# A four-layer graph network on one core: the last layer's adjacency chain projected before the wide gather

## Chip, cores and metric

The kernel runs on one core of a Trainium2 chip. The metric is the time of one execution in microseconds (us) on the device. One execution was also profiled; times in the text count from its first instruction.

## The reference

The reference applies four graph layers to 1354 rows of 256 features with a dense-stored adjacency matrix `adj`. Each layer works on `h = relu(layernorm(x))` and adds its result to `x`. The change lies in the last layer, called L3 in the code:

```python
S = adj + eye(n)
Rf = S / S.sum(1, keepdims=True)       # rows scaled by the row sums
Rb = S / S.sum(0)[:, None]             # rows scaled by the column sums
Xf = Xb = Xa = X; Z = 0
for s in range(2):
    A = adj_from_feats(Xa, W1, W2, W3)  # top-p attention, below
    Xf = Rf @ Xf;  Xb = Rb @ Xb;  Xa = A @ Xa
    Z = Z + (Xf @ U1[s] + Xb @ U2[s] + Xa @ U3[s])
out = layernorm(X + Z) * gamma + beta
```

`adj_from_feats` takes scores `Q W2 K^T` (1354 by 1354), sorts each row, keeps the largest entries until their softmax mass reaches 0.9, with the tie rule of a stable sort, and renormalizes. The kernel finds each row's limit without sorting.

## The kernel before, in words

Rows are worked on in `NT` = 11 tiles of 128. Each engine has its own program, written out in order, and the engines meet only at semaphores. An engine does its instructions in that order: TensorE (`pe`), VectorE (`dve`), ScalarE (`act`), GpSimd (`pool`, which stages query tiles for the scores) and SyncE (`sp`, which issues the loads).

The layer L3 has two steps, A0 and A1. Each goes through these stages:

- **Scores** (`scores_a`, lines 865 to 873): six matmuls per tile into one of two groups of banks, `SC` and `TP`. In A0 VectorE takes the eight largest of 16 parts of a row (`top_parts`, 1355 to 1363), in A1 the row's maximum (`top_a`, 1353). ScalarE then writes `exp` of the bank into `E` (`exp_a`, 605), and only that frees the bank for the score after next.
- **Search** (`search`, 1389 to 1444): the row limit is found bit by bit. In A0 VectorE does this on 128 candidates a row. In A1 each of eight turns passes over whole rows of `E`: VectorE takes seven tiles (1420), ScalarE counts the other four with a Relu and a Sign pass each (`coarse`, 618). Each turn ends when VectorE has ScalarE's counts (1428), and the next turn's counts need the new candidate (`cand_ready`, 1413).
- **Look below** (`look_below`, 1464 to 1503): two passes of VectorE per tile bring the eight largest entries below the limit.
- **First flag** (`raised_flag(0, ...)`, 1517 to 1525): VectorE asks through a tiny matmul on TensorE (`raised`, 986 to 990) whether any row is unsettled. If none is, the rows are kept by a simple comparison (`keep_e`). If one is, `settle_ties` (1544 to 1609) looks below a second time, marks equal entries (seven tiles on VectorE at 1563, four on ScalarE at 709 and 712, both after `set_limit`), raises a second flag, and `keep_untied` drops surplus ties tile by tile.
- **Last loop** of the step: keep a tile, turn it on TensorE, copy it, gather `A @ Xa` (841), read it out (1633 to 1639). In A1 the final layernorm and the output follow.

Beside this runs the **adjacency chain** on TensorE and ScalarE, which makes `Xf` and `Xb`. Before, `gather_s` (953 to 957) makes `S h` for a tile; ScalarE scales it twice (`scale_s`, 642 and 643) into `FG`, `rrow` and `rcol` being one over the row and column sums. Six tiles are done in A0 ahead of the first flag, five in A1 ahead of the wide gathers. `gather_t` (959 to 965) then makes `S FG`, 512 wide, into one of five banks; ScalarE scales it (`scale_t`, 650 and 651); `turn_t` turns both orders' rows (973); ScalarE copies them (`copy_t`, 660); `project_t` (976 to 984) multiplies by the four matrices of `U` in `UW` and adds `Y`; ScalarE writes `Y` (`out_t`, 667). In ScalarE's program the scalings stand between turns of `coarse`, and the copies stand ahead of its part of the ties. The strips of `adj` are loaded by SP, two buffers, each load waiting for the gather that used the buffer (350).

## Time and profile before

| | us |
|---|---|
| median of three runs (1090.9 to 1098.43) | 1096.87 |
| the profiled execution's own time | 1093.42 |
| its span, first to last instruction | 1091.4 |
| TensorE busy, share of the span | 929.3 (85%) |
| VectorE busy | 716.4 (66%) |
| ScalarE busy | 451.7 (41%) |

The shares are means over many stages with different limits. A timeline row gives start, duration, engine, line, operation, output from input, count and, in brackets, the idle time of the engine before it and what ended it. fp32 matmuls show as several passes. Step A0 of L3 begins at about 546 us, step A1 at 730.

### The profile page before, as it was taken

How to read it: one execution, taken by the hardware profiler on the slowest of the kernel's cores; microseconds unless marked ns; L12 is line 12 of the kernel's file. 1: busy time of each engine (PE TensorE's matmuls, PEld its weight loads, DVE VectorE, ACT ScalarE, POOL GpSimd, SP SyncE). 2: the span in 40 equal slices, each digit the busy share in tenths (PEclk: the TensorE clock that was granted, in tenths of full speed). 3: DMA queues.
4: the chain of work that ended last, by engine and by line, in shares of the span. 5: the costliest groups of instructions: out<-in, count | busy, mean ns of one | idle time of the engine just before them, and what ended most of it. 6: DMA issues, size and time to landing. Idle time of an engine off the chain costs nothing. (4 is left out here: it accounts for less than half of the span.)

```text
span 1091.4 us, 13928 instructions
## 1 busy us (share of the span) xinstructions
PE 929.3 (85%) x4777; PEld 769.2 (70%) x4777; DVE 716.4 (66%) x1518; ACT 451.7 (41%) x798; POOL 38.8 (4%) x101
## 2 busy tenths in 40 slices
PE   4998999959899888998767899786999899853885
PEld 3787888849799887998645798674844455643774
DVE  4644468874466645777477833246989996947996
ACT  3203754525333242332543254235989711244333
POOL 0000000000000000000013000001000000000000
PEclk9998999989999989999766999897999999995998
DMA  8100000000000000000020200020322200000001
GB/s 332 61 1 1 24 1 1 1 0 2 1 1 0 20 1 1 1 0 3 11 53 27 80 1 0 20 78 15 107 79 72 61 27 27 0 1 1 1 0 51
DMA packets 41809, 31.64 MB, mean 29 GB/s; under 512 B 3154, under 2 KB 39708, under 8 KB 41756
## 3 DMA queue, kind: packets, MB, share of 16 engines
q1 hardware_dynamic: 41756, 30.97, 9.2%
q8 instruction: 29, 0.48, 0.2%
q14 instruction: 24, 0.20, 0.1%
HBM read 29.58 MB, written 1.39 MB: 28 GB/s over the span
## 5 line engine op out<-in xcount | busy, mean ns | idle before, releaser
L618 ACT ACTIVATE act_out<-e_rows,small 128x1354 f32<-128x1354 f32 x64 | 90.2, 1415 | 7.9 <-DVE small L1413 7.9
L811 PE MATMUL out<-feat,adj_t 128*128 128x256 f32 (+1 forms) x374 | 84.2, 385 | 1.5 <-DVE x_rows L1159 1.5
L811 PEld LDWEIGHTS out<-feat,adj_t 128*128 128x128 f32 x374 | 71.7, 192 | 12.8 <-DVE x_rows L1159 1.9
L964 PE MATMUL scores<-feat_fb,adj_strip 128*128 128x512 f32 x154 | 67.3, 593 | 0.9 <-ACT feat_fb L643 0.9
L1128 DVE TENSOR_TENSOR strip_lo_buf<-tmp,strip_hi_buf 128x1408 fp32r<-128x1408 f32 x22 | 35.8, 1626 | 33.8 <-ACT strip_hi_buf L496 33.8
L841 PE MATMUL out<-u_rows_a,adj_strip 128*128 128x256 f32 x242 | 55.6, 388 | 0.0
L964 PEld LDWEIGHTS scores<-feat_fb,adj_strip 128*128 128x128 f32 x154 | 29.1, 190 | 36.4 <-issue 34.9
L841 PE MATMUL out<-h_rows,adj_strip 128*128 128x256 f32 x242 | 53.9, 379 | 0.0
L1420 DVE SCALAR_TENSOR_TENSOR tmp<-e_rows,small 128x1354 f32<-128x1354 f32 x32 | 52.0, 1625 | 0.0
L841 PEld LDWEIGHTS out<-u_rows_a,adj_strip 128*128 128x128 f32 x242 | 46.5, 196 | 6.2
L635 ACT ACTIVATE e_strip<-e_rows,small 128x1354 f32 (+1 forms) x22 | 31.3, 1421 | 45.8 <-DVE kept_tile L1689 20.6
L841 PEld LDWEIGHTS out<-h_rows,adj_strip 128*128 128x128 f32 x242 | 45.2, 190 | 5.7
L503 ACT ACTIVATE y_rows<-scores,small 128x1354 f32<-128x1354 f32 x12 | 16.7, 1395 | 64.2 <-DVE small L1305 64.2
L982 PE MATMUL turned_ps<-u_weights,u_turned_fb 128*128 128x256 f32 x176 | 41.0, 387 | 1.5 <-ACT u_turned_fb L660 1.5
L830 PE MATMUL out<-feat,y_rows 128*128 128x257 f32 x176 | 39.6, 380 | 1.6 <-DVE u_rows_l L1243 1.6
L667 ACT ACTIVATE y_rows<-turned_ps 128x256 f32<-128x256 f32 x11 | 4.2, 383 | 85.6 <-PE turned_ps L984 85.6
L803 PE MATMUL out<-feat_hi,strip_hi_buf 128*128 128x256 f32 x242 | 35.2, 295 | 4.6 <-issue 4.6
L1420 DVE SCALAR_TENSOR_TENSOR kept_tile<-e_rows,small 128x1354 f32<-128x1354 f32 x24 | 39.0, 1626 | 0.0
L964 PE MATMUL turned_ps<-feat_fb,adj_strip 128*128 128x512 f32 x88 | 38.4, 592 | 0.0
L830 PEld LDWEIGHTS out<-feat,y_rows 128*128 128x128 f32 x176 | 33.2, 189 | 6.9 <-issue 2.0
L541 ACT ACTIVATE y_rows<-s_left,vab 128x128 f32<-128x128 f32 x88 | 26.5, 388 | 27.8 <-PE out L830 27.2
L982 PEld LDWEIGHTS turned_ps<-u_weights,u_turned_fb 128*128 128x128 f32 x176 | 33.4, 195 | 6.1 <-ACT u_turned_fb L660 1.9
(371 smaller groups left out, 2241.7 us busy)
## 6 DMA issues: line engine op xcount, KB each, us to landing
adj_strip<-in_adjT SPq DMA_DIRECT2D x22, 704.0 KB, 4.7
adj_t<-in_adjT SPq DMA_DIRECT2D x11, 704.0 KB, 12.5
x_rows<-in_x SPq DMA_DIRECT2D x2, 512.0 KB, 4.0
tmp<-in_L_gnn_W_stack SPq DMA_DIRECT2D x2, 512.0 KB, 3.7
u_weights<-in_L_gnn_U SPq DMA_DIRECT2D x4, 256.0 KB, 3.4
out_rows<-y_rows SPq DMA_DIRECT2D x2, 512.0 KB
tmp<-in_L_gnn_U SPq DMA_DIRECT2D x2, 256.0 KB, 2.8
x_rows<-in_x SPq DMA_DIRECT2D x1, 384.0 KB, 5.3
```

What stands on the lines that cost most here:

```text
L503: act.activation(expt[b][:, 0:N], [SC, TP][b][:, 0:N], ACT.Exp, bias=nmax[:, bass.ds(t, 1)], accum_out=zsum[:, bass.ds(t, 1)]).then_inc(ex ...
L541: ins = act.activation(z[:, j, :], SLB[:, cols(t)], ACT.Identity, bias=vab[:, j, 2:3])
L618: act.activation(ACT_OUT[:, k % 2, :], E[:, t, :], [ACT.Relu, ACT.Sign][k % 2], bias=nudged[:, t:t + 1], accum_out=[relu_sum, sign_sum][k ...
L635: act.activation(tie_row[1], E[:, bass.ds(t, 1), :], ACT.Identity, bias=lifted[:, bass.ds(t, 1)], scale=LIFT).then_inc(row_diff, 1)
L803: ins = pe.matmul(OUT[b][:, c0:c0 + n], left[:, b, j, :], right[:, j, 0:n], start=(m == 0 and j == 0), stop=(m == 2 and j == NT - 1))
L811: ins = pe.matmul(bank[:, 0:n], AT[:, j, cols(t)], features[:, j, 0:n], start=(j == 0), stop=(j == NT - 1))
L830: ins = pe.matmul(OUT[1][:, 0:D + 1], jrows(l1_strip[t % 3])[:, j, :], F2[:, j, 0:D + 1], start=(j == 0), stop=(j == NT - 1))
L841: ins = pe.matmul(OUT[b][:, 0:D], ADJ[:, b, j, :], rows[:, j, :], start=(j == 0), stop=(j == NT - 1))
L964: pe.matmul(t_bank(t), ADJ[:, (NT + t) % 2, j, :], FG[:, j, :], start=(j == 0), stop=False)
L982: pe.matmul(t_z, UT[:, t % 2, KB * c + k, :], UW[:, k, c * D:(c + 1) * D], start=(c == 0 and k == 0), stop=False)
L1128: return dve.tensor_tensor(dst, src, hi.bitcast(F32), ALU.subtract)
L1420: last = counted(dve.scalar_tensor_tensor(out=out_t, in0=row_t, scalar=cand[:, t:t + 1], in1=row_t, op0=ALU.is_ge, op1=ALU.mult, accum_out ...
```

## The change

Where the second order was `(S (S h)) U`, the chain now forms `S ((S h) U)`, with the scalings in their places. `gather_s_part` makes `S h` unscaled; ScalarE copies it (`copy_s`), TensorE turns it (`turn_s`), ScalarE copies that (`turned_s`), TensorE multiplies by the second step's two matrices (`project_s`), and ScalarE scales the product into `FG` (`scale_g`). `gather_t` adds the first step's product of the same turned rows to the wide gather in one bank, and VectorE scales the two halves and adds them to `Y` (`finish_t`): five tiles after the search, three after the first look, three after the second. `scale_t`, `turn_t`, `copy_t`, `project_t` and `out_t` go.

Two first-order gathers are cut into blocks and stand between A0's scores; three more follow them, with projections of five tiles, and six tiles are left for A1. `U` is loaded twice, since its tile shares memory with weights of the projection between the steps. In A1 VectorE writes the negated scores to `E` while it takes the maximum, ScalarE's exponential works on `E`, and a bank is free once VectorE has read it (`scores_a` takes that semaphore as `read`). ScalarE does all first-order steps of A1 ahead of its first count; the first two turns of the search have eight tiles on VectorE, the other six seven. A1 raises no first flag and always settles ties; its last loop no longer waits for `t_done`. Removed bodies and lines without weight here are cut, and eight leading blanks.

```diff
@@ -30,17 +30,16 @@
 COARSE_BITS = {"A0": 5, "A1": 8}
-ACT_TILES = 4
+SEARCH_A1 = [(2, NT - 3), (6, NT - 4)]
 T_BANKS = 5
...
 TIES_DVE = {"A0": NT, "A1": NT - 4}
-S_FIRST = 6
-T_AMID = 6
+S_FIRST = 5
+S_AHEAD = 2
 PARTS = 16
...
 NCAND = 8 * PARTS
-DVE_TILES = NT - ACT_TILES
 PJ = {name: NT * k for k, name in enumerate(["L0", "L1", "L2a", "L2b", "L3q", "L3a"])}
...
@@ -290,16 +290,21 @@
     return pbank[r // 2][2]
-def s_half(t):
-    bank = pbank[0][t // 2] if t < 6 else TP[:, (t // 2 - 3) * BANK:(t // 2 - 2) * BANK]
-    return bank[:, (t % 2) * D:(t % 2 + 1) * D]
+def s_bank(t):
+    return (OUT if t < S_AHEAD else pbank[0])[t % 2]
+def g_bank(t):
+    return [SC[:, 2 * BANK:], TP[:, 0:BANK]][t % 2]
+def s_turned_rows(t):
+    return FT_A[:, t, :, :] if t < S_FIRST else FT_B[:, t - S_FIRST, :, :]
 def t_bank(t):
...
     return [SC, TP][k // 3][:, (k % 3) * BANK:(k % 3 + 1) * BANK]
-t_z, flag_out = TP[:, 2 * BANK:2 * BANK + D], TP[0:1, 2 * BANK + D:2 * BANK + D + 3]
+flag_out = TP[0:1, 2 * BANK:2 * BANK + 3]
 def cols(t):
     return bass.ds(t * P, P)
@@ -355,6 +360,8 @@
         for c, u in enumerate([u1[0], u2[0], u1[1], u2[1]]):
             sp.dma_start(UW[:, :, c * D:(c + 1) * D], w_rows(u)).then_inc(ld_u, 16)
+    sp.wait_ge(projected, PJ["L2b"] + NT)
+    u_weights()
     sp.wait_ge(projected, PJ["L3q"] + NT)
@@ -606,18 +613,26 @@
                            accum_out=zsum[:, bass.ds(t, 1)]).then_inc(exped, 1)
         return step
-    def coarse(name, first=0, last=None):
...
+    def exp_staged(t, b):
+        wait(act, maxed, SCO["A1"] + t + 1)
+        act.activation(E[:, bass.ds(t, 1), :], E[:, bass.ds(t, 1), :], ACT.Exp, bias=nmax[:, bass.ds(t, 1)],
+                       scale=-1.0, accum_out=zsum[:, bass.ds(t, 1)]).then_inc(exped, 1)
+    def coarse(turn0, turns, own, step0):
+        n = 2 * (NT - own)
+        with act.Fori(0, turns, 1) as i:
+            act.wait_ge(cand_ready, i + (turn0 + 1))
+            for k in range(n):
+                t = own + k // 2
                 if k >= 2:
-                    act.wait_ge(act_step, i * (2 * ACT_TILES) + (k - 1))
+                    act.wait_ge(act_step, i * n + (step0 + k - 1))
                 act.activation(ACT_OUT[:, k % 2, :], E[:, t, :],
...
                                accum_out=[relu_sum, sign_sum][k % 2][:, t:t + 1]).then_inc(act_step, 1)
+        act.wait_ge(act_step, step0 + n * turns)
+        return turn0 + turns, step0 + n * turns
     def strip_of_turned(name):
         def step(t, b):
@@ -636,35 +651,35 @@
                            scale=LIFT).then_inc(row_diff, 1)
         return step
-    def scale_s(t):
...
+    def copy_s(t):
+        act.wait_ge(s_gathered, t + 1)
         if t >= 2:
-            act.wait_ge(t_turned, t - 1)
...
+            act.wait_ge(s_turned, t - 1)
+        act.activation(FR[:, t % 2, :], s_bank(t)[:, 0:D], ACT.Copy).then_inc(s_scaled, 1)
+    def turned_s(t):
+        act.wait_ge(s_turned, t + 1)
+        act.activation(s_turned_rows(t), OUT[t % 2][:, 0:D].rearrange("p (k i) -> p k i", k=KB),
+                       ACT.Copy).then_inc(s_copied, 1)
+    def scale_g(t):
+        act.wait_ge(s_product, t + 1)
+        act.activation(FG[:, t, 0:D], g_bank(t)[:, 0:D], ACT.Copy, scale=rrow[:, t:t + 1])
+        act.activation(FG[:, t, D:2 * D], g_bank(t)[:, D:2 * D], ACT.Copy,
+                       scale=rcol[:, t:t + 1]).then_inc(g_made, 1)
+    def first_order(t0, t1):
+        copy_s(t0)
+        for t in range(t0, t1):
+            if t + 1 < t1:
+                copy_s(t + 1)
+            turned_s(t)
+            if t > t0:
+                scale_g(t - 1)
+        scale_g(t1 - 1)
     def exp_cand(t, b):
...
@@ -684,23 +698,11 @@
         turned_part(lambda c, n: TQH[:, :, bass.ds(c, n)], 1))
-    pipeline(act, (0, exp_a(SCO["A1"])))
...
+    pipeline(act, (0, exp_staged))
+    first_order(S_FIRST, NT)
+    ended = (0, 0)
+    for turns, own in SEARCH_A1:
+        ended = coarse(ended[0], turns, own, ended[1])
     act.wait_ge(projected, PJ["L3a"] + NT)
...
@@ -950,38 +952,51 @@
         pipeline(pe, (0, scores_l2(SCO[name], MSK[name])), (1, turn_l2(SCO[name])), (2, gather(name, one)))
-    def gather_s(t):
...
+    def gather_s_part(t, j0, j1):
+        if j0 == 0:
+            pe.wait_ge(ld_strip[t % 2], 16 * (t // 2 + 1))
+            if t >= S_AHEAD + 2:
+                pe.wait_ge(s_scaled, t - 1)
+        for j in range(j0, min(j1, NT)):
+            pe.matmul(s_bank(t)[:, 0:D], ADJ[:, t % 2, j, :], H[:, j, :], start=(j == 0), stop=False)
+        if j1 > NT:
+            pe.matmul(s_bank(t)[:, 0:D], ident[:, :], H[:, t, :], start=False, stop=True).then_inc(s_gathered, 1)
+    def turn_s(t):
+        pe.wait_ge(s_scaled, t + 1)
+        if t >= 2:
+            pe.wait_ge(s_copied, t - 1)
+        for k in range(KB):
+            ins = pe.transpose(OUT[t % 2][:, k * P:(k + 1) * P], FR[:, t % 2, k * P:(k + 1) * P], ident[:, :])
+        ins.then_inc(s_turned, 1)
+    def project_s(t):
+        pe.wait_ge(s_copied, t + 1)
+        if t >= 2:
+            pe.wait_ge(g_made, t - 1)
+        for k in range(KB):
+            ins = pe.matmul(g_bank(t), s_turned_rows(t)[:, k, :], UW[:, k, 2 * D:4 * D], start=(k == 0),
+                            stop=(k == KB - 1))
+        ins.then_inc(s_product, 1)
+    def first_order(t0, t1, ahead):
+        for t in range(t0 + ahead, t0 + 2):
+            gather_s_part(t, 0, NT + 1)
+        for t in range(t0, t1):
+            turn_s(t)
+            if t + 2 < t1:
+                gather_s_part(t + 2, 0, NT + 1)
+            project_s(t)
     def gather_t(t):
...
         if t >= T_BANKS:
-            pe.wait_ge(t_scaled, t - T_BANKS + 1)
+            pe.wait_ge(t_done, t - T_BANKS + 1)
+        for k in range(KB):
+            pe.matmul(t_bank(t), s_turned_rows(t)[:, k, :], UW[:, k, 0:2 * D], start=(k == 0), stop=False)
         for j in range(NT):
-            pe.matmul(t_bank(t), ADJ[:, (NT + t) % 2, j, :], FG[:, j, :], start=(j == 0), stop=False)
+            pe.matmul(t_bank(t), ADJ[:, (NT + t) % 2, j, :], FG[:, j, :], start=False, stop=False)
         pe.matmul(t_bank(t), ident[:, :], FG[:, t, :], start=False, stop=True).then_inc(t_gathered, 1)
...
     def raised(name, k):
         pe.wait_ge(flag_ready, 2 * (name == "A1") + k + 1)
@@ -1005,37 +1020,31 @@
         pe.wait_ge(proj_hi, PJ[pj] + NT)
-        pipeline(pe, (0, scores_a(SCO[name])))
-        pe.wait_ge(exped, SCO[name] + NT)
+        score_read = exped if name == "A0" else maxed
+        score = scores_a(SCO[name], score_read)
         if name == "A0":
             pe.wait_ge(h_rows, 2 * NT)
-            for t in range(S_FIRST):
-                gather_s(t)
+            blocks = [(t, j) for t in range(S_AHEAD) for j in range(NT + 1)]
+            for t in range(NT):
+                score(t, t % 2)
+                share = [len(blocks) * (t + k) // NT for k in range(2)]
+                for ahead, j in blocks[share[0]:share[1]]:
+                    gather_s_part(ahead, j, j + 1 if j < NT else NT + 1)
+            pe.wait_ge(score_read, SCO[name] + NT)
+            pe.wait_ge(ld_u, 16 * 4)
+            first_order(0, S_FIRST, S_AHEAD)
             raised(name, 0)
             raised(name, 1)
-            pe.wait_ge(s_scaled, S_FIRST)
+            pe.wait_ge(g_made, S_FIRST)
         else:
-            for t in range(S_FIRST, NT):
-                gather_s(t)
-            pe.wait_ge(s_scaled, NT)
-            for t in range(T_BANKS):
+            pipeline(pe, (0, score))
+            pe.wait_ge(score_read, SCO[name] + NT)
+            pe.wait_ge(ld_u, 16 * 8)
+            first_order(S_FIRST, NT, 0)
+            pe.wait_ge(g_made, NT)
+            for t in range(NT):
                 gather_t(t)
-            turn_t(0)
...
+            raised(name, 0)
         pipeline(pe, (0, turn_a(name)), (1, gather_whole(name)))
@@ -1350,7 +1359,8 @@
             wait(dve, scored, SCO[name] + t + 1)
-            dve.tensor_reduce(one(nmax, t), [SC, TP][b][:, 0:N], AX.X, ALU.max, negate=True).then_inc(maxed, 1)
+            dve.tensor_scalar(E[:, bass.ds(t, 1), :], [SC, TP][b][:, 0:N], -1.0, None, ALU.mult, ALU.min,
+                              accum_out=one(nmax, t)).then_inc(maxed, 1)
         def top_parts(t, b):
@@ -1386,12 +1396,31 @@
             return RC[:, t, :], cand_out[:, t, :], False
-        def search(s, turns, base, own, tile=whole_row):
+        def finish_t(t0, t1):
+            for t in range(t0, t1):
+                dve.wait_ge(t_gathered, t + 1)
+                dve.scalar_tensor_tensor(out=Y[:, t, :], in0=t_bank(t)[:, 0:D], scalar=rrow[:, t:t + 1],
+                                         in1=Y[:, t, :], op0=ALU.mult, op1=ALU.add).then_inc(t_half, 1)
+            for t in range(t0, t1):
+                dve.wait_ge(t_half, t + 1)
+                dve.scalar_tensor_tensor(out=Y[:, t, :], in0=t_bank(t)[:, D:2 * D], scalar=rcol[:, t:t + 1],
+                                         in1=Y[:, t, :], op0=ALU.mult, op1=ALU.add).then_inc(t_done, 1)
+        def search(s, segments, base, tile=whole_row):
             dve.memset(cut.bitcast(U32), BASE_BITS).then_inc(s, 1)
...
             dve.wait_ge(s, base + 2)
+            count, act_count = 2, 0
+            for turns, own in segments:
+                count += search_part(s, turns, base + count, own, tile, act_count)
+                act_count += turns * 2 * (NT - own)
+            return count
+        def search_part(s, turns, base, own, tile, act_count):
             steps = own + (7 if own < NT else 5)
             def search_turn(i):
...
@@ -1441,13 +1470,15 @@
                 search_turn(turns - 1)
-            return 2 + steps * turns
+            return steps * turns
         if name == "A0":
-            seq[0] += search(dve_seq, COARSE_BITS[name], seq[0], NT, cand_row)
+            seq[0] += search(dve_seq, [(COARSE_BITS[name], NT)], seq[0], cand_row)
         else:
-            seq[0] += search(dve_seq, COARSE_BITS[name], seq[0], DVE_TILES)
+            seq[0] += search(dve_seq, SEARCH_A1, seq[0])
+        if name == "A1":
+            finish_t(0, T_BANKS)
         then(dve.tensor_single_scalar(upper.bitcast(U32), cut.bitcast(U32),
@@ -1532,10 +1563,11 @@
             seq[0] = look_below(dve_seq, seq[0])
+            finish_t(T_BANKS, T_BANKS + 3)
         then(dve.tensor_tensor(open_, short, over, ALU.max))
...
             then(dve.tensor_tensor(open_, open_, miss, ALU.max))
-        unsettled = raised_flag(0, open_, then)
+            unsettled = raised_flag(0, open_, then)
         def set_limit():
@@ -1546,6 +1578,8 @@
             m2 = look_below(m, m1)
+            if name == "A1":
+                finish_t(T_BANKS + 3, NT)
             m3 = mass_above(m, m2, above)
...
@@ -1689,18 +1722,21 @@
             dve.scalar_tensor_tensor(out=kept_t[b][:, 0:N], in0=tie_row[1], scalar=1.0, in1=E[:, t, :],
                                      op0=ALU.is_ge, op1=ALU.mult, accum_out=one(zkept, t)).then_inc(kept, 1)
-        with dve.If(unsettled < 1):
...
+        def keep_untied_rows():
             settle_ties()
...
             pipeline(dve, (0, keep_untied), (2, read(GA[name], read_a)), *ends, peel=NT)
+        if name == "A1":
+            keep_untied_rows()
+        else:
+            with dve.If(unsettled < 1):
+                set_limit()
+                mark(flag_ready)
+                mark(flag_read)
+                pipeline(dve, (0, keep_e), (2, read(GA[name], read_a)), *ends, peel=NT)
+            with dve.If(unsettled >= 1):
+                keep_untied_rows()
         dve.wait_ge(gather_read, GA[name] + NT)
...
             dve.wait_ge(y_from_h, 1)
```

## Rows read from the trace of the kernel before

**Rows 1.** Waits of VectorE, 729 to 991 us: waiter, releaser, total us, times, longest.
```profile
DVE small L1573 <- ACT is_tie L712: 17.1, 1, 17.1
...
DVE small L1428 <- ACT act_out L618: 6.1, 8, 2.0
```

**Rows 2.** Timeline of ScalarE, second scores to ties.
```profile
759.76 1.39 ACT L605 ACTIVATE e_rows<-scores,small 128x1354 f32 x1 [0.65 <-DVE small L1353]
...
789.87 0.47 ACT L642 ACTIVATE feat_fb<-turned_ps,small 128x256 f32<-128x256 f32 x1 [1.30 <-PE turned_ps L957]
...
790.59 1.42 ACT L618 ACTIVATE act_out<-e_rows,small 128x1354 f32<-128x1354 f32 x1
...
974.10 1.41 ACT L709 ACTIVATE e_strip<-e_rows,small 128x1354 f32<-128x1354 f32 x1
...
984.28 1.33 ACT L712 ACTIVATE is_tie<-e_strip 128x1354 uint8<-128x1354 f32 x1
```

**Rows 3.** Timeline of VectorE from the end of the search to the ties.
```profile
868.21 0.17 DVE L1451 TENSOR_SCALAR small<-small 128x11 uint32<-128x11 uint32 x1 [0.21 <-DVE small L1437]
...
906.29 0.17 DVE L1535 TENSOR_TENSOR small<-small 128x11 f32<-128x11 f32 x1
...
916.95 0.25 DVE L1507 TENSOR_TENSOR top<-run,small 128x88 f32<-128x88 f32 x1 [1.35 <-issue]
...
985.80 1.20 DVE L1573 TENSOR_TENSOR small<-small 128x11 f32<-128x11 f32 x6 [17.07 <-ACT is_tie L712]
```

**Rows 4.** Timeline of VectorE, last second score and two turns of the search.
```profile
757.95 1.57 DVE L1353 TENSOR_REDUCE small<-scores 128x1354 f32 x1 [0.55 <-PE scores L871]
...
803.00 0.17 DVE L1409 TENSOR_TENSOR small<-small 128x11 uint32<-128x11 uint32 x1
...
803.28 1.62 DVE L1420 SCALAR_TENSOR_TENSOR tmp<-e_rows,small 128x1354 f32<-128x1354 f32 x1
...
829.10 0.17 DVE L1409 TENSOR_TENSOR small<-small 128x11 uint32<-128x11 uint32 x1
```

**Rows 5.** Timeline of VectorE, first scores and first flag.
```profile
570.26 2.54 DVE L1359 MAX8 u_rows_a<-scores 128x8 f32<-128x85 f32 x16 [1.15 <-PE scores L871]
...
577.45 2.54 DVE L1359 MAX8 u_rows_a<-scores 128x8 f32<-128x85 f32 x16 [1.16 <-PE scores L871]
...
620.80 0.06 DVE L1105 MEMSET ticks<- 128x1 f32 x1
```

**Rows 6.** Busy time of each engine, first and second scores; PEclk is the granted clock.
```profile
546.20:589.10 42.90, 26.58 (x67) 18.79 (x66) 30.16 (x188) 21.84 (x46) 13.89 (x20) 0.60 0.13 34
...
729.90:761.20 31.30, 20.02 (x66) 14.96 (x66) 17.16 (x11) 16.23 (x22) 5.21 (x18) 0.81 0.26 77
```

**Rows 7.** Timeline of TensorE, second scores and adjacency chain.
```profile
729.94 0.50 PE L870 MATMUL scores<-qk_t_hi,aq_hi_lo 128*128 128x512 f32 x1 [1.60 <-DVE y_rows L1714]
...
731.28 0.40 PE L870 MATMUL turned_ps<-qk_t_hi,aq_hi_lo 128*128 128x512 f32 x1
...
761.29 7.38 PE L956 MATMUL turned_ps<-h_rows,adj_strip 128*128 128x256 f32 x22 [3.49 <-ACT e_rows L605]
...
768.94 4.91 PE L956 MATMUL turned_ps<-h_rows,adj_strip 128*128 128x256 f32 x22
...
774.12 4.91 PE L956 MATMUL turned_ps<-h_rows,adj_strip 128*128 128x256 f32 x22
...
811.46 9.60 PE L964 MATMUL scores<-feat_fb,adj_strip 128*128 128x512 f32 x22
...
821.76 9.60 PE L964 MATMUL turned_ps<-feat_fb,adj_strip 128*128 128x512 f32 x22
...
842.36 0.60 PE L973 MATMUL out<-ident,feat_fb 128*128 128x128 f32 x4
```

**Rows 8.** The page's DMA issues: count, KB each, median us to landing.
```profile
adj_strip<-in_adjT SPq DMA_DIRECT2D x22, 704.0 KB, 4.7
```

**Rows 9.** Groups of VectorE by line, last loop: busy us, mean ns.
```profile
L1637 DVE SCALAR_TENSOR_TENSOR y_rows<-out,small,y_rows 128x256 f32<-128x256 f32 x11 | 5.3, 484 | 0.4
```

## What I expect of the change

> **What bounds the kernel now.** I read the chain of waits first. It ends in the last loop, which VectorE fills tile by tile and which the diff leaves alone but for one wait. So the question is when that loop can start, about 990 us into the span. Going back from there I read VectorE's waits by releaser. One wait of 17.1 us stands out: VectorE has marked its seven tiles of ties and waits for ScalarE's four [rows 1]. The timeline of ScalarE shows why: its tie pass starts only at 974.10 and runs to 985.6 [rows 2], since it first copies for the adjacency chain on TensorE. The timeline of VectorE shows a second gap: the first look ends at 906.29, the second begins at 916.95 [rows 3]; between them lies the flag, for which TensorE has to finish a gather that is in its queue. That VectorE reaches line 1573 at all says that the second step settles ties in this run already, so "always" adds no work.
>
> The search before that (to 868.21, [rows 3]) is shared: a turn takes 13.05 us, half of 829.10 less 803.00 [rows 4], with seven tiles on VectorE and eight counts of 1.42 us on ScalarE [rows 2]. Each turn ends with VectorE waiting for ScalarE's counts, 6.1 us in eight turns [rows 1]. The reader should note 789.87: a scaling of the chain stands ahead of the third turn's counts, waits 1.30 us for TensorE, and the counts begin at 790.59 only [rows 2].
>
> **The change, part by part.** I sum against the profiled execution, 1093.42 us (span 1091.4 and 2.0 around it); the median shown, 1096.87, is 3.4 above it.
>
> *First scores and first flag.* Two gathers of 24 blocks move in between the eleven scores. A bank now goes round score, VectorE, ScalarE in 7.19 us for two tiles [rows 5], at a granted clock of 0.60 (0.5 is 1.2 GHz, 1.0 is 2.4) [rows 6]. A score took 1.34 us at full clock [rows 7], some 2.4 at half. With the blocks (2.2 per tile, 0.95 us at full clock) TensorE has no long gaps, so I expect the full clock: a round is 1.35, 2.75 and 1.55 with three handoffs of 0.1, so 5.95 for two tiles. Over eight tiles that is 5 us less. Against it, the blocks of the first tile stand ahead of the second score and wait for the first strip, 4.7 us from its issue [rows 8]: 1.5 us lost. I take 3.5 off; at half clock it would be 4 on. Behind the scores TensorE has three gathers, five turns and five projections, some 27 us against VectorE's 32 to the flag; it no longer makes the flag wait (0.8 us after 620.80, [rows 5]). In sum **4.3 off**, between 6 off and 4 on. The weights' extra load stands on SP ahead of the strips, long before either is needed: nothing, and 2 us of issue if that cover were gone. The last gathers of that stage and the loop behind it are unchanged.
>
> *Second scores.* VectorE copies the negated scores out and takes the maximum in one pass, which frees the bank; the exponential follows from the copy. No row shows that pass; between the 1.57 us of the present reduction from the same bank [rows 4] and the 1.62 of a pass that writes a tile [rows 4] I take 1.62. A bank's round is 1.35, 1.62 and handoffs of 0.3, so 1.65 us per tile: with the first pass 1.5 after the scores' start at 729.94 [rows 7] the last ends at 749.6 and the last exponential (1.39, [rows 2]) at 751.2, not 761.15: 9.9 earlier. With scores at half clock it is 1 to 3 earlier.
>
> *The search.* Here lies the cost. ScalarE now does the whole first-order work of tiles 5 to 10 ahead of its first count, and that work is TensorE's: six gathers of 5.18 (774.12 less 768.94), six projections of four passes at 0.43 (a wide gather is 24 passes in 10.30, from 811.46 to 821.76), turns of at most 0.3 (four transposes in 0.60) [rows 7], the last two copies and scalings in the open, 2 us, and 1 us for a clock that starts low. That is 45.7 us from 749.7, so ScalarE is free at 795.4. VectorE has its eight tiles of the first turn at 765 and waits 39 us. Then six counts (8.5 us) and the end of the turn: 805.2. The second turn has eight passes of 1.62 or less and the same handoffs, 14.3: 819.4. Six turns as now: 78.3. The search ends at 897.8, not 868.2: **29.6 on** with the 9.9 included, between 27 and 40.
>
> The Trainium skill, "TensorE: Matmul & The Clock Gate", section on architectural detail, calls the queues of ScalarE and VectorE strict FIFO. By that the counts wait for all of the first-order work, as 789.87 shows in small; were they let past it, the sum would be that of the first rival below.
>
> *Finishing on VectorE.* Twenty-two operations of 256 elements from a bank take the place of ScalarE's scalings, copies and outputs and of TensorE's second projection. The row nearest is line 1637, 484 ns [rows 9]: **10.6 on**, all on the path, since VectorE is the bound there; less where they overlap, 8 at the least.
>
> "VectorE: DVE Perf Modes" of the Trainium skill, section on the TRN2 errata, gives 120 cycles and one per element from PSUM. An estimate from it is 392 ns, 8.6 us for the 22, and the sum would be 2 lower. Line 1637, at 484 ns, does not agree.
>
> *TensorE's wide gathers.* Each grows by four passes, to 12.0 us, and the second turning and projection go. Five fit in the banks and are done by 856; the sixth waits for VectorE to finish the first tile after the search, and behind it stand the other gathers, the flag and the last loop's turns. From 901 three more take 36 us and a cold start some 2.5 (the first gather after the idle 3.49 took 7.65 until the next, not 5.18, [rows 7]): 939.4. VectorE needs them after its first look, which took 38.1 (868.21 to 906.29, [rows 3]), at 940.7. So nothing, with 1.3 us to spare; at most 6 on. The last three have longer.
>
> *Flag and ties.* No first flag: 916.95 less 906.29 [rows 3] but for 0.2, **10.4 off**. ScalarE has nothing ahead of its ties, so its 11.5 us run beside VectorE's seven passes of up to 1.62: of 17.1 us some 0.9 stay, **16.2 off**. What is late next is VectorE itself, from 795 to the end.
>
> Sum: 29.6 and 10.6, less 4.3, 10.4 and 16.2, is **9.3 on**: 1102.7 against the profiled execution, 1106.2 against the median. I say 1105.
>
> **The rivals.** *Counts are not held up.* If ScalarE's first counts came out between its first-order steps, the search would end 9.9 earlier and not 29.6 later: 1093.4 less 30 is 1063, some 1067 against the median. It decides from where ScalarE is free 20 us sooner, before 775; six tiles would then cost 4.2 us each, less than one gather. Against it: 789.87 and the order in the diff. For it: no row shows the new order at work. A change that did not do what it says would be this one too.
>
> *A low clock in both score stages.* They stand at 0.60 and 0.81 now [rows 6]. A score and its blocks at half clock are 4.3 us per tile against 3.6, and in the second step 2.5 per tile against 1.65: up to 8 and 9 on, of which I count 10 together: 1115. Against it: TensorE would then have no gap at all.
>
> *TensorE becomes the bound in the wide gathers*, by a slower restart than 2.5 us or a bank freed later. The spare is 1.3 us, and three finishing stages hang on it: 5 on, 1110.
>
> **How the numbers follow.** Forecast 0.63 (its own range 1099 to 1112), first rival 0.09, low clock 0.15, wide gathers 0.13. A measurement of this kernel tells about 1%, 11 us, from no change: the bounds are 1086 and 1107.8. Of the forecast 0.20 lies above, of the third rival 0.08, all of the second: slower 0.43. Faster is the first rival, 0.09. The rest, 0.48, is within. The range 1095 to 1116 leaves out the first rival and the upper part of the second.
>
> **What would show it.** Second scores one tile per 1.65 us; one wait of VectorE for ScalarE's counts of about 39 us in the first turn; no wait for ties above 2 us and no second look delayed; TensorE idle for some 45 us while the search runs; line 1573 some 13 us later counted from the second scores' start. The prediction is wrong if ScalarE counts before 780, if the two score stages run at half clock, or if VectorE waits for a wide gather.

## The result, and the profile after

The changed kernel takes 1099.35 us (median of 16 runs, 1097.21 to 1104.79), the kernel before 1092.84 (16 runs, 1090.77 to 1098.43): the ratio is 1.006, with a 95% interval of 1.0042 to 1.0079. The profiled execution took 1098.81 us (span 1097.0), 5.6 more in its span than the one of before (1091.4). The time lies in the range, below the point of 1105.

VectorE's waits come first again, 740 to 1000 us (waiter, releaser, total us, times, longest), the view of [rows 1]:

```profile
DVE small L1457 <- ACT act_out L631: 41.6, 7, 38.5
...
DVE small L1607 <- ACT is_tie L714: 1.0, 1, 1.0
DVE y_rows L1403 <- DVE small L1466: 0.6, 1, 0.6
```

The wait of 17.1 us for ScalarE's ties [rows 1] is down to 1.0, and a wait of 38.5 us for ScalarE's counts stands in the list instead. No wait for a wide gather is in it. The timeline of ScalarE shows what is done in those 38.5 us [rows 2]:

```profile
745.19 1.43 ACT L619 ACTIVATE e_rows<-e_rows,small  x1 [0.24 <-DVE e_rows L1362]
...
750.49 0.38 ACT L659 ACTIVATE s_rows<-scores 128x256 f32<-128x256 f32 x1 [3.78 <-PE scores L963]
755.67 0.38 ACT L659 ACTIVATE s_rows<-scores 128x256 f32<-128x256 f32 x1 [4.80 <-PE scores L963]
...
789.86 0.47 ACT L671 ACTIVATE feat_fb<-scores,small 128x256 f32<-128x256 f32 x1
790.22 1.42 ACT L631 ACTIVATE act_out<-e_rows,small 128x1354 f32<-128x1354 f32 x1
```

From its last exponential to its first count it is mostly idle; it waits for TensorE, tile by tile, with the counts behind it in its queue. VectorE's timeline, from the second scores to the ties [rows 3, 4]:

```profile
740.02 1.57 DVE L1362 TENSOR_SCALAR_CACHE_REDUCE e_rows<-scores 128x1354 f32 x1 [0.15 <-PE scores L873]
...
743.37 1.57 DVE L1362 TENSOR_SCALAR_CACHE_REDUCE e_rows<-scores 128x1354 f32 x1 [0.17 <-PE scores L873]
...
798.79 0.16 DVE L1457 SCALAR_TENSOR_TENSOR small<-small 128x3 f32<-128x3 f32 x1 [38.54 <-ACT act_out L631]
...
799.80 0.17 DVE L1438 TENSOR_TENSOR small<-small 128x11 uint32<-128x11 uint32 x1
...
891.31 0.17 DVE L1466 TENSOR_TENSOR small<-small 128x11 f32<-128x11 f32 x1
892.06 1.27 DVE L1403 SCALAR_TENSOR_TENSOR y_rows<-scores,small,y_rows 128x256 f32<-128x256 f32 x3 [0.58 <-DVE small L1466]
...
895.98 0.16 DVE L1482 TENSOR_SCALAR small<-small 128x11 uint32<-128x11 uint32 x1
...
934.05 1.27 DVE L1403 SCALAR_TENSOR_TENSOR y_rows<-scores,small,y_rows 128x256 f32<-128x256 f32 x3
935.24 1.26 DVE L1407 SCALAR_TENSOR_TENSOR y_rows<-scores,small,y_rows 128x256 f32<-128x256 f32 x3
936.41 0.16 DVE L1567 TENSOR_TENSOR small<-small 128x11 f32<-128x11 f32 x1
936.61 0.25 DVE L1538 TENSOR_TENSOR top<-run,small 128x88 f32<-128x88 f32 x1
...
991.78 0.58 DVE L1607 TENSOR_TENSOR small<-small 128x11 f32<-128x11 f32 x3 [1.04 <-ACT is_tie L714]
```

The two passes at 740.02 and 743.37, two tiles apart, are one bank's round: 3.35 us, 1.68 per tile. The second look begins 0.20 us behind 936.41, where 10.66 lay between the same operations before (906.29 and 916.95, [rows 3]). Ten finishing operations take the 3.92 us from 892.06 to 895.98, six the 2.36 us from 934.05 to 936.41.

TensorE as the finishing stages begin (compare [rows 7]):

```profile
894.64 3.48 PE L996 MATMUL scores<-u_weights,s_turned_b 128*128 128x512 f32 x4 [43.91 <-DVE y_rows L1407]
897.96 9.61 PE L998 MATMUL scores<-feat_fb,adj_strip 128*128 128x512 f32 x22
...
908.26 1.88 PE L996 MATMUL scores<-u_weights,s_turned_b 128*128 128x512 f32 x4
...
931.43 1.02 PE L999 MATMUL scores<-feat_fb,ident 128*128 128x512 f32 x2
932.29 1.88 PE L996 MATMUL turned_ps<-u_weights,s_turned_b 128*128 128x512 f32 x4
```

The eighth gather ends at 932.45 (931.43 and 1.02), VectorE arrives at 934.05: 1.6 us to spare.

The first scores, on VectorE and by the busy times of the stretch (us, PE, PEld, DVE, ACT, POOL, then the granted clock); the second scores are the second stretch [rows 5, 6]:

```profile
562.18 2.54 DVE L1369 MAX8 u_rows_a<-scores 128x8 f32<-128x85 f32 x16
...
568.31 2.53 DVE L1369 MAX8 u_rows_a<-scores 128x8 f32<-128x85 f32 x16
```

```profile
544.60:587.50 42.90, 30.35 (x123) 23.14 (x123) 31.98 (x201) 23.16 (x50) 13.91 (x20) 0.92 0.25 68
725.20:746.60 21.40, 17.73 (x73) 12.98 (x74) 17.25 (x22) 16.56 (x22) 5.22 (x18) 1.00 0.39 114
```

Two tiles take 6.13 us, not 7.19 [rows 5], and both stretches run near or at full clock, not at 0.60 and 0.81 [rows 6].

### The profile page after: what moved, and what is told of

Same layout as the page of the kernel before. It is cut to its first block and busy times, and to the rows that moved or that the text cites. A ratio compares the mean times of both kernels' runs of the same rounds, so it can differ in the third digit from the quotient of the medians.

```text
span 1097.0 us, 13540 instructions
## 1 busy us (share of the span) xinstructions
PE 900.4 (82%) x4599; PEld 728.9 (66%) x4599; DVE 727.3 (66%) x1551; ACT 431.5 (39%) x757; POOL 38.8 (4%) x101
## 5 line engine op out<-in xcount | busy, mean ns | idle before, releaser
L631 ACT ACTIVATE act_out<-e_rows,small 128x1354 f32<-128x1354 f32 x60 | 84.5, 1411 | 15.0 <-DVE small L1442 15.0
L961 PE MATMUL scores<-h_rows,adj_strip 128*128 128x256 f32 x198 | 46.0, 390 | 1.8 <-DVE e_rows L1362 1.8
L996 PE MATMUL scores<-u_weights,s_turned_b 128*128 128x512 f32 x16 | 9.1, 700 | 43.9 <-DVE y_rows L1407 43.9
L961 PEld LDWEIGHTS scores<-h_rows,adj_strip 128*128 128x128 f32 x198 | 38.2, 196 | 7.3 <-DVE e_rows L1362 2.1
L1449 DVE SCALAR_TENSOR_TENSOR kept_tile<-e_rows,small 128x1354 f32<-128x1354 f32 x26 | 42.3, 1626 | 0.0
L711 ACT ACTIVATE e_strip<-e_rows,small 128x1354 f32<-128x1354 f32 x4 | 5.7, 1425 | 89.7 <-DVE small L1574 89.6
```

The lines of the kernel that those rows point to most:

```text
L631: act.activation(ACT_OUT[:, k % 2, :], E[:, t, :], [ACT.Relu, ACT.Sign][k % 2], bias=nudged[:, t:t + 1], accum_out=[relu_sum, sign_sum][k ...
L961: pe.matmul(s_bank(t)[:, 0:D], ADJ[:, t % 2, j, :], H[:, j, :], start=(j == 0), stop=False)
L1449: last = counted(dve.scalar_tensor_tensor(out=out_t, in0=row_t, scalar=cand[:, t:t + 1], in1=row_t, op0=ALU.is_ge, op1=ALU.mult, accum_out ...
```

## The experiments

My theory: ScalarE's first count stands in its queue behind the first-order work of six tiles, which goes at TensorE's pace, and that loss of 28 us in the search eats what the staged scores, the flag, the ties and the first scores give. The rivals: VectorE's own load is what bounds the search; TensorE's wide gathers are the bound; the gains do not exist by themselves, because another wait takes them back.

Code that no experiment touches moves the traces against each other: the first maximum of the first scores starts anywhere from 547.15 to 551.42 us in the twelve traces. So I compare two stretches, read off the timelines: **A**, from that maximum to the first of the second scores, and **B**, from there to the line behind the ties (1573 before, 1607 after). The rows from which they are counted, besides those shown above and in [rows 3, 7], are the first maximum before, then the first maximum and the first second score after:

```profile
549.74 2.54 DVE L1359 MAX8 u_rows_a<-scores 128x8 f32<-128x85 f32 x16 [2.50 <-PE scores L871]
```

```profile
548.16 2.54 DVE L1369 MAX8 u_rows_a<-scores 128x8 f32<-128x85 f32 x16 [2.47 <-PE scores L873]
725.25 0.50 PE L872 MATMUL scores<-qk_t_hi,aq_hi_lo 128*128 128x512 f32 x1 [1.60 <-DVE y_rows L1750]
```

Each A and B is read from one trace. Where the code of stretch A is that of the changed kernel, A lies between 176.79 and 179.41 us, so differences of less than some 2.6 us in it tell nothing. Medians stand beside them, and each ratio is to runs of the kernel before on the same chip; the medians come from different chips, on which the kernel before took 1092.84 to 1094.59 us.

| kernel | A, us | B, us | median, us | ratio to before, 95% interval |
|---|---|---|---|---|
| before | 180.20 | 255.86 | 1092.84 | 1 |
| after | 177.09 | 266.53 | 1099.35 | 1.006 (1.0042 to 1.0079) |
| staged scores alone, on before | 182.09 | 245.06 | 1081.57 | 0.9874 (0.984 to 0.9908) |
| ties on VectorE, on before | 180.22 | 245.45 | 1081.4 | 0.9891 (0.9862 to 0.9919) |
| no gathers ahead | 187.01 | 266.50 | 1111.17 | 1.0139 (1.0108 to 1.017) |
| four tiles first | 176.96 | 273.63 | 1107.29 | 1.0135 (1.0106 to 1.0163) |
| two turns alone | 179.41 | 244.07 | 1079.37 | 0.9838 (0.9798 to 0.9878) |
| counts between | 176.79 | 234.75 | 1072.88 | 0.9792 (0.9763 to 0.9821) |
| counts between, fewer | 177.03 | 231.52 | 1064.79 | 0.9752 (0.9724 to 0.978) |
| flag back | 177.19 | 268.12 | 1102.16 | 1.0087 (1.0053 to 1.0121) |
| four in the second stage | 176.80 | 275.85 | 1111.43 | 1.0179 (1.0123 to 1.0235) |
| one half of finishing | 178.57 | 263.77 | 1094.92 | 1.0022 (0.9993 to 1.005) |

**Two turns alone.** VectorE does not need ScalarE in the first two turns.

```diff
-SEARCH_A1 = [(2, NT - 3), (6, NT - 4)]
+SEARCH_A1 = [(2, NT), (6, NT - 4)]
...
             for turns, own in SEARCH_A1:
-                ended = coarse(ended[0], turns, own, ended[1])
+                if own < NT:
+                    ended = coarse(ended[0], turns, own, ended[1])
```

> The changed kernel, but VectorE counts all eleven tiles in the first two search turns and ScalarE joins from the third. Theory (ScalarE's first count stands in its queue behind the whole first-order work, until 790 us, and VectorE idles 38.5 us for it): two turns of eleven passes of 1.55 us and 1.3 of small steps end at 784, the third, with ScalarE's counts from 790, at 802.5, five more of 13.0 end at 867.5, not 891.5: 24 us less than the changed kernel, 1075 us, and faster than the kernel before. Rival 1 (VectorE's own load sets the search, the long wait is only where slack shows): six more passes, 9.3 us more, 1109. Rival 2 (TensorE's wide gathers are the bound right behind): the wait moves to the finishing stages, and 5 us or more of the 24 come back, 1080 or above.

B fell by 22.5 us, the median by 20. Six passes more on VectorE made the kernel faster, so its load is not what bounds the search in the changed kernel. The waits of this run, 740 to 1000 us:

```profile
DVE small L1458 <- ACT act_out L631: 10.6, 6, 8.0
```

In the third turn VectorE still waits 8.0 us for the first counts. Of the 24 us that I expected 1.5 are missing. They lie in the first gather behind the second scores, which took 6.48 us here and 5.02 in the changed kernel (last section):

```profile
750.54 6.48 PE L962 MATMUL scores<-h_rows,adj_strip 128*128 128x256 f32 x22 [1.83 <-DVE e_rows L1363]
```

**Counts between.** Nothing but ScalarE's order is altered.

```diff
...
-            first_order(S_FIRST, NT)
-            ended = (0, 0)
-            for turns, own in SEARCH_A1:
+            first_order(S_FIRST, NT, {
+                -1: [(0, NT - 3, 0, 3, 0)], 0: [(0, NT - 3, 3, 6, 0)], 1: [(1, NT - 3, 0, 3, 6)],
+                2: [(1, NT - 3, 3, 6, 6)], 3: [(2, NT - 4, 0, 4, 12)], 4: [(2, NT - 4, 4, 8, 12)]})
+            act.wait_ge(act_step, 20)
+            ended = (3, 20)
+            for turns, own in [(5, NT - 4)]:
                 ended = coarse(ended[0], turns, own, ended[1])
```

Each entry is (turn, first tile, first count, behind the last count, steps before), issued behind that tile's copies and scalings in `first_order`.

> The changed kernel with only ScalarE's order altered: the counts of the first three turns (20 of them) stand between its first-order steps, three or four per tile, as the first rival of the prediction had it. Theory (order of ScalarE's queue is the whole loss): no wait of 38.5 us; turns of 14 us twice and 13.0 six times from 747.4 end the search at 853 to 856, not 891.5; 36 to 38 us less, 1061 to 1065. Rival (the counts then hold up TensorE's first-order work, each slot by up to 5.7 us, and the five wide gathers end late): the first-order work ends 15 us or more later, VectorE waits for a wide gather at its first finishing stage, and the time is 1075 to 1085.

B fell by 31.8 us, the median by 26.5, where 36 to 38 were expected. The wait of 38.5 us is gone; the longest that is left for a count is 3.3:

```profile
DVE small L1476 <- ACT act_out L631: 5.4, 5, 3.3
DVE small L1476 <- ACT act_out L682: 4.3, 3, 3.0
```

On ScalarE a slot looks like this:

```profile
761.96 0.47 ACT L670 ACTIVATE feat_fb<-turned_ps,small 128x256 f32<-128x256 f32 x1
762.32 0.48 ACT L671 ACTIVATE feat_fb<-turned_ps,small 128x256 f32<-128x256 f32 x1
762.67 1.44 ACT L682 ACTIVATE act_out<-e_rows,small 128x1354 f32<-128x1354 f32 x1
764.08 1.43 ACT L682 ACTIVATE act_out<-e_rows,small 128x1354 f32<-128x1354 f32 x1
765.49 1.42 ACT L682 ACTIVATE act_out<-e_rows,small 128x1354 f32<-128x1354 f32 x1
766.89 0.38 ACT L659 ACTIVATE s_rows<-scores 128x256 f32<-128x256 f32 x1
...
794.04 1.42 ACT L631 ACTIVATE act_out<-e_rows,small 128x1354 f32<-128x1354 f32 x1
```

Three counts fill the time in which ScalarE waited for TensorE. Counted from the second scores' start, the first count behind the work comes at 70.1 us, 65.0 in the changed kernel: the rival's hold-up of TensorE exists, at 5 us and not 15. The search ended at 858.4, that is 134.5 behind the scores' start, where I expected 127.8 to 130.8: the third and fourth turn took 15.6 us each, not 13.0, since they still wait for counts (3.0 and 3.3 us). The runs of this kernel lie from 1064.57 to 1074.66 and the profiled one is the fastest, at a mean granted clock of 0.939 against 0.933 to 0.936 in the others; why it was lower there no trace shows, so the size is better read from B.

**Counts between, fewer.** As above, with six counts in the first four turns.

```diff
-SEARCH_A1 = [(2, NT - 3), (6, NT - 4)]
+SEARCH_A1 = [(4, NT - 3), (4, NT - 4)]
...
-                2: [(1, NT - 3, 3, 6, 6)], 3: [(2, NT - 4, 0, 4, 12)], 4: [(2, NT - 4, 4, 8, 12)]})
+                2: [(1, NT - 3, 3, 6, 6)], 3: [(2, NT - 3, 0, 3, 12)], 4: [(2, NT - 3, 3, 6, 12)]})
-            act.wait_ge(act_step, 20)
-            ended = (3, 20)
-            for turns, own in [(5, NT - 4)]:
+            act.wait_ge(act_step, 18)
+            ended = (3, 18)
+            for turns, own in [(1, NT - 3), (4, NT - 4)]:
```

> As the run with ScalarE's counts between its first-order steps, but the first four turns with eight tiles on VectorE and six counts, so that the third and fourth turn (15.7 and 15.6 us there) no longer wait for ScalarE. Theory: two turns shorter by some 1.7 us each, but the fifth wide gather ends at 856.2 in that run, against 858.4 for its search, so that VectorE then waits for TensorE: 2 to 3 us less than that run, 1070 by its median of 1072.9, 1061 by its profiled run. Rival (ScalarE's counts hold TensorE's first-order work up by 4 us there, and fewer of them give that back too): 4 us less, 1068 or 1060.

B fell by another 3.2 us, between the two expectations. The fifth gather did not bind: it ended at 854.0, 3.2 us ahead of the search, and the count behind the first-order work began 67.5 us from the scores' start (726.02 here), not 70.1:

```profile
793.49 1.42 ACT L631 ACTIVATE act_out<-e_rows,small 128x1354 f32<-128x1354 f32 x1
```

```profile
852.99 1.02 PE L1018 MATMUL turned_ps<-feat_fb,ident 128*128 128x512 f32 x2
```

So fewer counts gave 2.6 of TensorE's hold-up of 5 us back as well, as the rival had it. This is the fastest version of the study: 0.9752 of the kernel before.

**Four tiles first.** One more tile's first-order work ahead of the first count.

```diff
-S_FIRST = 5
+S_FIRST = 4
```

> The changed kernel with four tiles of first-order work ahead of the first flag and seven, not six, between the second scores and ScalarE's first count. Theory (ScalarE's queue holds the counts, at 7.1 us for each tile of first-order work): the one long wait grows from 38.5 to 45.6 us and nothing comes back ahead of the first flag, where TensorE waits 2.4 us for VectorE already: 7 us more, 1106.5. Rival (the two sides balance, what the second step loses the first gains): 1099.

```profile
DVE small L1457 <- ACT act_out L631: 48.7, 7, 45.7
```

The long wait is 45.7 us, B is 7.1 longer, A is unchanged (176.96). The wait follows the queue's content tile by tile.

**Staged scores alone**, put into the kernel before (`exp_staged` as in the change; `scores_a` waits for the semaphore that it is given).

```diff
-                    dve.tensor_reduce(one(nmax, t), [SC, TP][b][:, 0:N], AX.X, ALU.max, negate=True).then_inc(maxed, 1)
+                    dve.tensor_scalar(E[:, bass.ds(t, 1), :], [SC, TP][b][:, 0:N], -1.0, None, ALU.mult, ALU.min,
+                                      accum_out=one(nmax, t)).then_inc(maxed, 1)
...
-            pipeline(act, (0, exp_a(SCO["A1"])))
+            pipeline(act, (0, exp_staged))
...
-                pipeline(pe, (0, scores_a(SCO[name])))
-                pe.wait_ge(exped, SCO[name] + NT)
+                score_read = exped if name == "A0" else maxed
+                pipeline(pe, (0, scores_a(SCO[name], score_read)))
+                pe.wait_ge(score_read, SCO[name] + NT)
```

> The kernel before with the staged second scores alone (VectorE copies the negated scores out with their maximum in one pass, the exponential reads the copy, TensorE waits for the pass and not for the exponential). Theory: 1.65 us per tile, the stage ends 9.9 us earlier, and everything behind it depends on VectorE or on work that starts earlier by as much: 1083 us, faster than the kernel before by 0.9%. Rival: the gain is given back where VectorE waits next (first counts behind a gather, the flag behind TensorE's queue, the ties behind ScalarE's copies): 1090 to 1093, no difference.

```profile
DVE flag_int L1531 <- PE turned_ps L994: 9.9, 2, 9.5
DVE small L1436 <- ACT act_out L618: 4.2, 8, 0.6
```

Before, the first of these two was:

```profile
DVE flag_int L1523 <- PE turned_ps L988: 8.9, 2, 8.5
```

B fell by 10.8 us: the 9.9 of the scores, and some of the search's waits for ScalarE's counts, 4.2 us in place of 6.1 [rows 1]. Only the flag took some of it back, 1.0 us.

**Ties on VectorE**, in the kernel before.

```diff
-TIES_DVE = {"A0": NT, "A1": NT - 4}
+TIES_DVE = {"A0": NT, "A1": NT}
...
-                    if own < NT:
+                    if name == "A1":
                         set_limit()
...
-            act.wait_ge(tie_mark, 2 * (NT - TIES_DVE["A1"]))
...
-                        dve.wait_ge(tie_mark, 2 * (NT - TIES_DVE[name]))
```

> The kernel before with all eleven tie passes on VectorE. Theory (ScalarE's four tie passes came late there because its copies for the adjacency chain stood ahead of them, not because ties are long): four more passes of 1.55 us take the place of a wait of 17.1, 10.9 less than the kernel before, 1083.6 on the chip where it took 1094.5. Rival (the last loop would have waited for those copies anyway): 0 to 3 us less.

B fell by 10.4 us and the last loop's own waits did not grow: the 17.1 us were ScalarE's lateness, not the work of ties.

**No gathers ahead.**

```diff
-S_AHEAD = 2
+S_AHEAD = 0
```

> The changed kernel without the two gathers among the first scores (they stand behind the scores, as the other three). Theory: the score stage goes back to a tile per 3.6 us and a lower clock, 2.5 to 3.5 us; and TensorE, which had 2.4 us to spare before the first flag, gets 10.4 us more ahead of it, so the flag waits 8 us: 10.5 to 11.5 us more than the changed kernel, 1110. Rival 1 (VectorE's search of 32 us still covers TensorE): 2.5 to 3.5 more, 1102 to 1103. Rival 2 (what the trace shows as gain in that stage is only the offset between two runs): 1099.

A grew by 9.9 us, B stayed. VectorE's waits, 540 to 632 us, and the stretch of the first scores:

```profile
DVE flag_int L1554 <- PE turned_ps L1003: 8.7, 1, 8.7
```

```profile
547.00:590.50 43.50, 26.50 (x77) 19.10 (x77) 31.27 (x191) 22.65 (x48) 13.93 (x20) 0.63 0.13 34
```

The flag waits 8.7 us for TensorE, and the granted clock is back at 0.63. So the moved gathers are worth 9.9 us given the new first-order work, 8.4 of it as room ahead of the flag, which waits 0.3 us in the changed kernel.

**Flag back**, behind the eighth wide gather.

```diff
-                    unsettled = raised_flag(0, open_, then)
+                unsettled = raised_flag(0, open_, then)
...
-                    any_bad = raised_flag(1 if name == "A0" else 0, bad, step)
+                    any_bad = raised_flag(1, bad, step)
...
                         gather_t(t)
-                    raised(name, 0)
+                        if t == T_BANKS + 2:
+                            raised(name, 0)
+                    raised(name, 1)
```

> The changed kernel with a flag behind the first look put back (its value is read and not used; TensorE raises it right behind the eighth wide gather, so that no gather that is in its queue stands ahead of it). Theory (the 10.4 us saved were the wait for TensorE's queue, the flag itself is small steps): 2 to 3 us more than the changed kernel, 1102. Rival (the flag's own round over TensorE and the register load is the price): 9 to 10 us more, 1109.

B grew by 1.6 us, a little less than expected. Of the 10.5 us between the looks before, some 9 were the gather in TensorE's queue; a flag in a better place would have cost nearly as little as none.

**Four in the second stage.**

```diff
-                    finish_t(T_BANKS, T_BANKS + 3)
+                    finish_t(T_BANKS, T_BANKS + 4)
...
-                        finish_t(T_BANKS + 3, NT)
+                        finish_t(T_BANKS + 4, NT)
```

> The changed kernel with four tiles, not three, finished behind the first look (and two, not three, behind the second). Theory (TensorE runs only 1.6 to 1.7 us ahead of VectorE there, at 12.0 us for a wide gather): VectorE waits some 9 us for the ninth gather, which ends at 944.3 in the trace of the changed kernel, and nothing of it comes back: 9 us more than the changed kernel, 1108.5. Rival (TensorE has more in hand than that, since it sits idle for 25 us ahead of the last flag): 0 to 3 us more, 1099 to 1102.

```profile
DVE y_rows L1403 <- PE turned_ps L999: 9.3, 1, 9.3
```

B grew by 9.3 us. TensorE's 25 us of idle time ahead of the last flag are no spare here; the spare is the 1.6 us ahead of the second stage.

**One half of finishing.**

```diff
-                                                 in1=Y[:, t, :], op0=ALU.mult, op1=ALU.add).then_inc(t_half, 1)
-                    for t in range(t0, t1):
-                        dve.wait_ge(t_half, t + 1)
-                        dve.scalar_tensor_tensor(out=Y[:, t, :], in0=t_bank(t)[:, D:2 * D], scalar=rcol[:, t:t + 1],
-                                                 in1=Y[:, t, :], op0=ALU.mult, op1=ALU.add).then_inc(t_done, 1)
+                                                 in1=Y[:, t, :], op0=ALU.mult, op1=ALU.add).then_inc(t_done, 1)
```

> The changed kernel with eleven of the 22 finishing operations left out (the second half of each row, so the adjacency chain's column-scaled part is missing from the sum). Theory, from starts 0.39 us apart in the trace of the changed kernel: 4.3 us from the second scores' start to the line behind the ties, 262.2 and not 266.5, and 1095. Rival 1 (each costs its duration of 484 ns): 5.3 us, 261.2, and 1094. Rival 2 (finishing lies beside TensorE's gathers and costs nothing): 266.5 and 1099.

```profile
DVE small L1453 <- ACT act_out L631: 43.2, 7, 40.1
```

B fell by 2.8 us only, but the long wait for ScalarE is 40.1 us here, 1.6 longer, for the same cause as in the run with two turns alone (a first gather of 6.59 us, last section); without it the 11 operations left out are worth 4.4 us, 0.40 each. They lie on the path, and each costs its place in the row, not its duration.

## Why the prediction was right, and where its sizes were off

The forecast was the likeliest mechanism, and it is what happened. By its own terms, the measured side read from the timelines (positions counted from the second scores' start, 729.94 before and 725.25 after):

| term | forecast | measured | read from |
|---|---|---|---|
| first scores and flag | -4.3 | -3.1 | stretch A |
| second scores (in the next term) | -9.9 | -9.8 | last exponential ends at 31.21 [rows 2] and 21.37 |
| search | +29.6 | +28.2 | ends at 138.06 [rows 3] and 166.23 |
| finishing | +10.6 | +8.6 | 3.92, 2.36 and 2.36 us for 10, 6 and 6 operations |
| first flag of the second step | -10.4 | -10.5 | 10.66 [rows 3] and 0.20 |
| ties | -16.2 | -16.0 | waits of 17.07 [rows 3] and 1.04 |
| wide gathers | 0 | 0 | 1.6 us to spare |

Line 1573 (1607 after) was to come some 13 us later from the second scores' start, and came 10.7 later.

*Search.* ScalarE was to be free 45.7 us behind the last maximum (the terms given for it add up to 46.2 with turns at 0.3); it was 45.3 behind it (744.94 to 790.22). The wait was to be 39 us and is 38.5. The first turn ended 9.6 us later, against 9.8, and the other seven took 91.7, against 92.6. That the queue does not let the counts past is shown three ways: the wait grows by a tile's 7.1 us with one more tile in front, it goes when the counts are placed between, and it shrinks to 8.0 when the counts are asked for two turns later. The first rival, counts not held up, was priced at 30 us less than the kernel before; the version that really has them between is 24.5 us below it in A and B together, and with fewer counts 27.5.

*Finishing* is the term that I mis-sized most. I multiplied a duration (484 ns) by 22, but the operations overlap: each is 473 to 484 ns long and the next starts 0.39 later. The estimate of 8.6 us from the Trainium skill, "VectorE: DVE Perf Modes", section on the TRN2 errata, which I had set aside because line 1637 did not agree, was the better one. Line 1637 stands alone between other work, so its duration says nothing of a row of its kind.

*First scores.* The clock rose as forecast (0.60 to 0.92), and two tiles take 6.13 us against my 5.95. The start lost 1.35 us, near my 1.5, but the eight tiles behind it took 24.3 us against 28.1 before (556.26 to 580.57, and 556.49 to 584.63): 3.8 less and not 5, since the new rounds are longer than mine and the first of the old ones was shorter than 7.19. The flag gave 0.9, near my 0.8. The 1.2 us between forecast and measurement is within what A varies by with the same code.

*The other rivals.* No score stage ran at half clock. The wide gathers were as near to binding as I had said, 1.6 us against 1.3, and the run with four tiles in the second stage shows what lies beyond. A slower restart was one way there; it took 1.6 us (13.62 between the first two wide gathers behind the search, 12.02 later), not 2.5.

*From the sum to the median.* The terms make 7.2 us, where I had 9.3; A and B together are 7.6 longer. The code ahead of A was 1.6 us faster in the one profiled execution and the stretch behind the ties 0.4, which leaves the 5.6 of the spans. My point stood 8 above a median of three runs (1096.87) that lay 4 us above the median of 16, which is most of the distance from 1105 to 1099.35.

So the change is not one slow idea. Single parts are worth 10 us and more each, staged scores and prompt ties shown alone on the kernel before; the order on ScalarE's queue alone costs 32 us by B. With that order mended the whole is 2.1% faster than the kernel before, and 2.5% with six counts in the first four turns.

## What to carry to other kernels

Before moving a chain's steps together on an engine, list what stands behind them in that engine's queue and who waits for it: an engine that idles most of a stretch can still hold up the one that bounds the kernel. Work that waits for another engine and work that is ready belong alternately in one queue, in portions that fit into the waits. For a row of short operations of one kind take the distance between their starts, not the duration of a lone one.

## What the runs showed of the hardware

*The clock after a short pause.* After 43.91 us without work the first wide gather took 1.6 us more than the next ones. In the run with counts between, TensorE was idle for 5.35 us only, and it cost more, 2.2 us (861.54 to 875.75, against 12.02). The granted clock of the 5 us behind the pause was 0.69 in the changed kernel (from 894.6) and 0.57 there (from 861.5), between the two levels of 0.5 (1.2 GHz) and 1.0 (2.4 GHz):

```profile
861.54 3.75 PE L1015 MATMUL scores<-u_weights,s_turned_b 128*128 128x512 f32 x4 [5.35 <-DVE y_rows L1426]
865.09 9.97 PE L1017 MATMUL scores<-feat_fb,adj_strip 128*128 128x512 f32 x22
```

*The same pause, two outcomes.* Behind the second scores TensorE pauses for 1.83 or 1.84 us in all ten versions with staged scores. In seven, the changed kernel among them, the first gather then takes 5.0 us; in three (two turns alone, staged scores alone, one half of finishing) it took 6.5 to 6.6. With one half of finishing left out, work that comes some 145 us later, the granted clock from 747 to 752 us was 0.77, against 1.00 in the changed kernel. First the row of the changed kernel:

```profile
745.00 5.02 PE L961 MATMUL scores<-h_rows,adj_strip 128*128 128x256 f32 x22 [1.83 <-DVE e_rows L1362]
```

Then that of the other, and its stretch:

```profile
746.06 6.59 PE L961 MATMUL scores<-h_rows,adj_strip 128*128 128x256 f32 x22 [1.84 <-DVE e_rows L1362]
```

```profile
747.00:752.00 5.00, 5.00 (x19) 4.17 (x18) 3.89 (x12) 0.76 (x2) 0.00 (x0) 0.77 0.00 0
```

In the same three traces stretch A, which none of the three edits touches, is long for its code (179.41, 182.09 and 178.57 us). What decides between the two outcomes no run here tells apart.
